# Adding an attention mask on VectorE, fused with the row maximum, in a one-core attention and gated feed-forward kernel

### What does this kernel compute?

```python
q = (layernorm(x) @ Wq)   # per head [256, 64]
k, v = split(context @ Wkv)
attn = einsum('bhnd,bhmd->bhnm', q, k) * SCALE
attn = where(mask[:, None, :, :], attn, -inf)
attn = softmax(attn, axis=-1)
out = einsum('bhnm,bhmd->bhnd', attn, v) @ Wo
x = x + tanh(g_xattn) * out
# then: layernorm, quantised gate / up / down products (width 768), residual
```

### Which lines change?

TensorE no longer writes the mask. VectorE adds it: for each head one fused operation reads the scores from PSUM and the mask from SBUF, writes the sum into the probabilities' tile and its maximum into `smax`. ScalarE takes the exponential in place, in SBUF. TensorE may write a tile of scores again when the maxima are taken, not when the exponentials are. The order of the score matmuls goes by pairs of heads, and VectorE's loop over the steps 4 to 7 is written out.

```diff
+LOWEST = -3e38
...
-                        last = act.activation(prob[:, qt, h, :], s_ps[qt][:, h, :], ACT.Exp, bias=neg_max[:, qt, h:h + 1],
+                        last = act.activation(prob[:, qt, h, :], prob[:, qt, h, :], ACT.Exp, bias=neg_max[:, qt, h:h + 1],
                                               scale=SCALE, accum_out=psum_row[:, k:k + 1])
...
                 def scores(qt):
-                    at_least(pe, "exp_done", TT * (u - 2) + qt + 1)
-                    for a in range(2):
-                        pe.matmul(s_ps[qt][:, 2 * a:2 * a + 2, :], ident_bf[:, :], mask_add[:, bass.ds(u - 1, 1), qt, :].to_broadcast([P, 2, M]),
-                                  start=True, stop=False)
-                    for n, (e, f) in enumerate(PASSES):
-                        for h in range(H):
-                            a, hp = (h % 2) * HD, h // 2
-                            mm = pe.matmul(s_ps[qt][:, place(h), :], qT[e][a:a + HD, hp, qt * P:(qt + 1) * P], kT[f][a:a + HD, hp, :],
-                                           start=False, stop=n == len(PASSES) - 1 and hp == H // 2 - 1)
+                    at_least(pe, "smax_done", 2 * (TT * (u - 2) + qt + 1))
+                    for hp in range(H // 2):
+                        for n, (e, f) in enumerate(PASSES):
+                            for half in range(2):
+                                a = half * HD
+                                mm = pe.matmul(s_ps[qt][:, place(2 * hp + half), :], qT[e][a:a + HD, hp, qt * P:(qt + 1) * P],
+                                               kT[f][a:a + HD, hp, :], start=n == 0, stop=n == len(PASSES) - 1)
                     mm.then_inc(s["s_ready"], 1)
...
-                    at_least(pe, "mask_ready", 2 if attend else 1)
                     scores(0)
...
                 def row_max_of(qt):
                     at_least(dve, "s_ready", TT * (u - 1) + qt + 1)
-                    dve.tensor_reduce(smax[:, qt, 0:2, 0:2], s_ps[qt][:, :, :].rearrange("p (a b) m -> p a b m", a=2), AX.X, ALU.max) \
-                        .then_inc(s["smax_done"], 1)
-                    at_least(dve, "smax_done", TT * (u - 1) + qt + 1)
+                    for hp in range(H // 2):
+                        for half in range(2):
+                            p = place(2 * hp + half)
+                            last_of_pair = dve.tensor_tensor_reduce(
+                                prob[:, qt, p, :], s_ps[qt][:, p, :], mask_add[:, bass.ds(u - 1, 1), qt, :].rearrange("p o m -> p (o m)"),
+                                1.0, LOWEST, ALU.add, ALU.max, smax[:, qt, p // 2, p % 2:p % 2 + 1])
+                        last_of_pair.then_inc(s["smax_done"], 1)
+                    at_least(dve, "smax_done", 2 * (TT * (u - 1) + qt + 1))
...
                 if score:
+                    at_least(dve, "mask_ready", 2 if attend else 1)
                     row_max_of(0)
...
-            with dve.Fori(2, B // 2) as i:
-                for b in range(2):
-                    step(2 * i + b, b, True, True, True)
+            for u in range(4, B):
+                step(u, u % 2, True, True, True)
```

### What does the profiler show before the change?

The page is one execution under the profiler, slowest core; times in us unless marked ns, Lnnn a source line. Parts: engine busy times, 40 slices in busy tenths (PEclk is TensorE's granted clock), DMA queues, the critical chain, the costliest instruction groups (busy, mean ns, idle before and its releaser), DMA issues.

```text
span 279.7 us, 5084 instructions
## 1 busy us (share of the span) xinstructions
PE 250.7 (90%) x1862; PEld 174.2 (62%) x1862; DVE 224.4 (80%) x393; ACT 190.0 (68%) x340; POOL 111.7 (40%) x99
## 2 busy tenths in 40 slices
PE   4877989999999999886899999998987988977995
PEld 3756787879796979575555554443332433666884
DVE  2998998967777676887867564599999899999983
ACT  3458475889689967576266646999999991546730
POOL 3535250737993896111120740699602200001230
PEclk9999999999999999999999999999996899999999
DMA  7894101010100000000500000000000991001574
GB/s 246 254 375 142 40 1 40 0 37 0 37 1 0 1 0 0 1 2 31 197 0 2 0 0 0 4 0 0 0 0 11 202 213 28 0 0 16 72 98 118
DMA packets 10145, 15.17 MB, mean 54 GB/s; under 512 B 912, under 2 KB 6032, under 8 KB 10128
## 3 DMA queue, kind: packets, MB, share of 16 engines
q1 hardware_dynamic: 7856, 9.44, 10.1%
q0 software_dynamic: 1728, 4.72, 10.0%
q10 hardware_dynamic: 544, 0.79, 0.8%
HBM read 8.13 MB, written 3.67 MB: 42 GB/s over the span
## 4 chain that ended last, share of the span: by engine, by line
PE 49%; DVE 24%; ACT 17%; issue 6%; DMA 1%; POOL 1%; ACTq 0%; DVEq 0%; POOLq 0%
PE pair L646 19%; PE s_ps L646 14%; ACT xqT L586 4%; PE pair L664 4%; PE s_ps L691 3%; ACT prob L459 3%; PE pair L719 3%; ACT w_in L590 2%; ACT u_sb L575 2%; DVE smax L1021 2%; DVE g_sb L1274 2%; PE s_ps L686 2%; DVE stats L961 1%; PE pair L865 1%; ACT uq L581 1%
## 5 line engine op out<-in xcount | busy, mean ns | idle before, releaser
L646 PE MATMUL s_ps<-xqT,w_in 128*128 128x512 f16 (+1 forms) x240 | 54.2, 379 | 1.5 <-ACT u_sb L575 1.4
L646 PEld LDWEIGHTS s_ps<-xqT,w_in 128*128 128x128 f16 (+1 forms) x240 | 22.9, 98 | 29.3 <-issue 3.4
L459 ACT ACTIVATE prob<-s_ps,neg_max 128x256 f32<-128x256 f32 x64 | 29.6, 489 | 8.2 <-DVE neg_max L1025 8.2
L298 POOL TENSOR_TENSOR prob<-prob,inv_sum 128x1024 f32<-128x1024 f32 x14 | 26.8, 1920 | 12.7 <-DVE inv_sum L1030 12.7
L641 PE MATMUL pair<-wdT,ident 128*128 128x512 f16 x116 | 29.0, 407 | 2.7 <-DVE row_max L1274 1.8
L367 POOL TENSOR_SCALAR gq<-g_sb,f_gate,ones 128x1024 int16<-128x1024 f32 x12 | 23.1, 1940 | 12.9 <-DVE f_gate L1217 12.9
L389 POOL DMA_DIRECT2D out_x<-w_in x6 | 5.2, 871 | 49.0 <-DVE w_in L1321 49.0
L641 PEld LDWEIGHTS pair<-wdT,ident 128*128 128x128 f16 x116 | 11.8, 104 | 18.5 <-DVE row_max L1274 2.7
L318 POOL TENSOR_TENSOR w_nat<-w_nat,blk 128x1536 f32<-128x1536 f32 x6 | 16.7, 2787 | 8.7 <-DVE xq L1186 8.2
L1021 DVE TENSOR_REDUCE smax<-s_ps 128x4 f32<-128x1024 f32 x16 | 19.5, 1220 | 0.7
L305 POOL TENSOR_TENSOR rstd<-var_eps,minus_half 128x2 f32<-128x2 f32 x8 | 5.6, 696 | 33.3 <-DVE var_eps L983 33.3
(11 more groups left out here) (182 smaller groups left out, 614.9 us busy)
## 6 DMA issues: line engine op xcount, KB each, us to landing
uq<-u_sb POOLq DMA_DIRECT2D x6, 512.0 KB, 9.4
ctx_sb<-in_ctx SPq DMA_DIRECT2D x8, 256.0 KB, 3.9
out_x<-x_all SPq DMA_DIRECT2D x8, 256.0 KB, 3.0
out_x<-w_in POOLq DMA_DIRECT2D x6, 256.0 KB, 4.0
x_all<-in_x SPq DMA_DIRECT2D x1, 1024.0 KB, 10.2
w_nat<-in_L_ffn_w_gate SPq DMA_DIRECT2D x1, 768.0 KB, 11.9
w_nat<-in_L_ffn_w_up SPq DMA_DIRECT2D x1, 768.0 KB, 13.2
w_nat<-in_L_ffn_w_down SPq DMA_DIRECT2D x1, 768.0 KB, 13.0
```

Of the source, the lines that this page charges most:

```text
L298: pool.tensor_tensor(prob[:, qt, :, :], prob[:, qt, :, :], inv_sum[:, qt * H:(qt + 1) * H].unsqueeze(2).to_broadcast([P, H, M]), ALU.mult) \
L459: last = act.activation(prob[:, qt, h, :], s_ps[qt][:, h, :], ACT.Exp, bias=neg_max[:, qt, h:h + 1], scale=SCALE, accum_out=psum_row[:, k: ...
L646: mm = pe.matmul(dst, w, r, start=start and n == 0, stop=n == len(pairs) - 1)
```

### How fast was the old version?

| | |
|---|---|
| time, median of 3 runs | 282.19 us (281.68 to 285.18) |
| profiled execution, its own time | 281.54 us |
| its span, first to last instruction | 279.7 us |
| mean granted TensorE clock | 0.988 |
| TensorE matmuls (PE) busy | 250.7 us, 90% of the span, 1862 instructions |
| VectorE (DVE) busy | 224.4 us, 80%, 393 instructions |
| ScalarE (ACT) busy | 190.0 us, 68%, 340 instructions |
| GpSimd (POOL) busy | 111.7 us, 40%, 99 instructions |
| share of the chain that ended last | PE 49%, DVE 24%, ACT 17% |

### Faster or slower?

New time over old: 1.0127, so slower.

| | before | after |
|---|---|---|
| time, median | 282.16 us (281.68 to 285.18, 4 runs) | 286.25 us (284.00 to 287.05, 4 runs) |
| ratio after / before | | 1.0127, 95% interval 1.008 to 1.0175 |
| profiled execution, its own time | 281.54 us | 285.47 us |
| its span | 279.7 us | 283.7 us |
| mean granted TensorE clock | 0.988 | 0.982 |

The account below looks back on a forecast made before the run. TensorE bounded attention units four to seven, but a loop through row maxima, exponentials, keys' copy and value projection was expected to take over. Terms +2.2, +0.9, +0.8 and +0.9 gave +4.8: 287.0 us, range 282.6 to 291.2.

Parts of the forecast that it names:

- TensorE gives back at most 0.86 us a step, and the loop keeps most of it: Attention units four to seven: removing the mask matmuls frees at most 0.86 us a unit; another loop takes the bound.
- The loop enters the second set of exponentials through the second row maximum: Units four to seven: value projection waits for keys' copy, behind the second exponentials, which wait for the second row maximum.
- Four fused operations cost 0.41 us each, +0.43 for each maximum: VectorE's row maximum of 1.22 us becomes four fused operations, 1.65 us together; +0.86 us a unit for both maxima.
- The exponentials from SBUF cost 0.03 us more each: ScalarE's exponentials now read SBUF: 0.03 us more each, 0.12 us behind the second maximum.
- Together +0.55 us a step, +2.2 for four: Units four to seven: loop grows about 0.9 us, loses 0.2 to 0.4 to slack and overlap; +0.55 each, +2.2 for four.
- The forecast's own terms for the loop, 0.86 and 0.12: Growth of the loop in a unit: 0.86 us for the two maxima, 0.12 for exponentials behind the second maximum.
- Step 3: Attention unit three, bound by VectorE: +0.9 us.
- the steps ahead of it: Attention units one and two: +0.9 us together.
- the maxima and exponentials of step 8: Attention unit eight, where both maxima lie ahead of the exponentials on the chain of waits: +0.8 us.
- Earlier scores don't help, as VectorE comes to them late: Attention units: scores ready earlier gain nothing, since VectorE reaches the first maximum late by its own work.
- VectorE's loop written out counts for nothing: Unrolling VectorE's loop was counted as nothing in the sum.

### Why the prediction came near, and which of its terms were off

The kernel went from 282.2 to 286.2 us where 287.0 was forecast. The main cause is the one that was forecast: TensorE was not the only thing that bound the attention steps. A loop of waits through the exponentials and the keys' copy on ScalarE, the keys' low part on VectorE and the value projection stood 0.15 us a step behind it. The change takes 0.86 us of matmuls a step from TensorE and lengthens that loop. The number that shows it: in the changed kernel a step takes 13.63 us, and with the mask matmuls put back 13.64. The sum behind the forecast was about twice too large, though, and a cost that it didn't hold, TensorE's lower clock, filled most of the difference. That the total came out near is luck.

- *TensorE gives back at most 0.86 us a step, and the loop keeps most of it.* Right. With the mask matmuls taken away and nothing in their place, a step shrank from 13.42 to 13.27 us and the kernel took 281.07 us beside 282.11.
- *The loop enters the second set of exponentials through the second row maximum.* This step missed. In steps 4 to 7 of the changed kernel the second maximum is never on the chain of waits: the second set follows ScalarE's copy of the attention output. In step 6 the two are almost tied (the negation ended at 93.43 us, the exponentials started at 93.47); in the kernel before the negation had ended at 91.53 and the exponentials started at 91.78, right behind that copy. The chain comes into the first set from ScalarE's preparation of the feed-forward weights in steps 4 and 6 and from the first maximum in steps 5 and 7. So all eight exponentials of a step stand in the loop, where the forecast counted four. With the exponentials reading PSUM again, the chain did go through both maxima.
- *Four fused operations cost 0.41 us each, +0.43 for each maximum.* This step failed in size. The duration was right (0.42 us), but consecutive ones start 0.34 us apart, because each overlaps the end of the one before it; a maximum grew by 0.24 us (1.25 to 1.49). The forecast took durations for distances between starts.
- *The exponentials from SBUF cost 0.03 us more each.* Too low: 0.05 each, 1.98 us for four instead of 1.79. With the exponentials reading PSUM again (the mask left out of them, and TensorE released by them), a step took 13.49 us instead of 13.63. The Trainium skill says on the page "VectorE: DVE Perf Modes", in the section on the TRN2 errata, that ScalarE's operations with a source in SBUF pay a fixed extra cost for each instruction; the 0.05 us agree in sign, and no run here varied the length that would show it to be fixed.
- *Together +0.55 us a step, +2.2 for four.* It was +0.21 a step and +0.84: 0.15 gained by TensorE's relief, 0.22 lost to the fused operations, 0.14 to the reads from SBUF, in the order in which the runs add them. The forecast's own terms for the loop, 0.86 and 0.12, are 0.98 and went on as 0.9. Step 3, where VectorE sets the pace, lost 0.49 us (0.9 forecast); the steps ahead of it 0.61 (0.9); the maxima and exponentials of step 8 0.43 (0.8). That is 2.4 us against 4.8 forecast, and the fastest executions of the two kernels, 281.5 and 283.9 us, differ by as much.
- *Nothing was said of TensorE's clock.* That was the missing term. In step 8 TensorE waits 1.75 us where it had waited 0.23, and in the profiled execution the granted clock was 0.72 in the 6 us behind it. With 32 matmuls in that wait whose results nothing uses, the clock there was 1.00 and the stretch 1.36 us shorter; the median fell to 284.61 us, 1.1 to 1.6 us under the two medians of the changed kernel. So the 4.0 us between the two profiled executions are 2.4 us of longer steps, 1.4 us of clock in step 8 and 0.3 us behind it. Two of eight executions of the changed kernel kept the full clock, at 283.9 and 284.0 us.
- *What stays open of the clock.* In step 3 of some executions it was 0.89, which made the step 1.5 us longer; this is seen in one profile of the changed kernel and in the one with the filled wait, and its cause isn't known. At the start of the feed-forward part it was 0.70 to 0.73 in all five profiles of kernels without the mask matmuls and 1.00 in the two with them. The part from the reduction over all maxima to the end took 148.5 to 149.0 us in the five and 148.2 to 148.3 in the two; no run settles the reason.
- *Earlier scores don't help, as VectorE comes to them late.* The trace agrees: the first scores of the step were done at about 88.0 us and VectorE took them up at 89.26, from its own chain. *VectorE's loop written out counts for nothing* was not tried alone, so that part of the 0.22 us is not separated: in step 6 the first maximum starts 0.78 us behind the statistics ahead of it (88.48 to 89.26) where it was 0.88 (86.96 to 87.84).

So the direction and the main mechanism, a second loop close behind TensorE, were right, and the way through that loop was in part another. The growth of the steps was forecast 2.4 us too large in all, and the clock, which stood in no term of the sum, mostly made up for it.

### What carries over to other kernels?

Before taking work from the engine that looks bound, find the next loop of waits and its slack: here 0.86 us of work was worth 0.15. Cost a run of short operations by the distance between their starts, not by their durations, and count the source's memory too (0.05 us for each exponential of 256 elements). Matmuls taken away near a wait may cost the clock (here 1.36 us in step 8): look at the granted clock behind every wait that the change makes longer.

### What did the runs show of the hardware?

- VectorE's fused add and maximum on 128x256 elements (f32 from PSUM, bf16 from SBUF, f32 to SBUF) took 0.42 us, with the next starting after 0.34; one reduction over 1,024 elements took 1.22. So with the mask added and the sum written a tile's maximum took only 0.24 us more (1.49 instead of 1.25).
- An exponential of 256 elements with a row sum started every 0.50 us from SBUF, every 0.45 from PSUM.
- Behind waits of 1.75, 1.76 and 1.60 us in step 8, TensorE ran partly at 1.2 GHz (mean granted clock 0.72, 0.73 and 0.74 in the 6 us behind them); behind 1.36 us (mask matmuls taken away, nothing else), 0.81 us (mask matmuls back in the changed kernel) and a filled wait it stayed at 1.00 there. Each is one profiled execution.
